# Adding the old accumulator rows on TensorE with an identity product, copied back by ScalarE

## The diff under test

The product of a pair no longer closes its sum; an identity matrix times the tile's old rows in `g_agg` is added to it on TensorE (`sum_before`), and ScalarE copies the closed sum from PSUM back over the old rows (`keep_sum`). `gather_up` and its two calls go from VectorE's program. `sum_before` stands in TensorE's program after the products of both pairs for pair 0, and after `add` of the step before for pair 1.

```diff
@@ sum_rows, TensorE
-                        last = nc.tensor.matmul(acc_ps[:, b, 0:D + HEADS], sel[:, s % 2, b * PAIR + m, :], got[:, q, b * PAIR + m, 0:D + HEADS],
-                                                start=(m == 0), stop=(m == PAIR - 1))
-                    last.then_inc(acc_mm[b], 1)
+                        nc.tensor.matmul(acc_ps[:, b, 0:D + HEADS], sel[:, s % 2, b * PAIR + m, :], got[:, q, b * PAIR + m, 0:D + HEADS],
+                                         start=(m == 0), stop=False)
+
+            def sum_before(g, s, b):
+
+                tile = pe.value_load(slot_tile[0:1, bass.ds(quad_no(g, s) * PAIRS + b, 1)], min_val=0, max_val=NT - 1)
+                pe.wait_ge(acc_ok[1 - b], START + quad_no(g, s) + b)
+                pe.sem_inc(passed_pe, 1)
+                nc.tensor.matmul(acc_ps[:, b, 0:D + HEADS], ident[:], agg[:, bass.ds(tile, 1), :].rearrange("p i f -> p (i f)"),
+                                 start=False, stop=True).then_inc(acc_mm[b], 1)
@@ chunk, TensorE
                     sum_rows(g, s)
+                    sum_before(g, s, 0)
                     if s + 1 < STATES:
                         spread_b(g, c, s + 1)
...
                         add(g - 1, 1 - c, STATES - 1)
+                    sum_before(g, s, 1)
                     target_scores(g, s + 2) if s + 2 < STATES else target_scores(g + 1, s + 2 - STATES)
@@ ScalarE
+            def keep_sum(g, s, b):
+
+                tile = act.value_load(slot_tile[0:1, bass.ds(quad_no(g, s) * PAIRS + b, 1)], min_val=0, max_val=NT - 1)
+                act.wait_ge(acc_mm[b], START + quad_no(g, s) + 1)
+                act.sem_inc(passed_act, 1)
+                nc.scalar.activation(agg[:, bass.ds(tile, 1), :].rearrange("p i f -> p (i f)"), acc_ps[:, b, 0:D + HEADS],
+                                     ACT.Copy).then_inc(acc_ok[b], 1)
@@ chunk, ScalarE
                     exponential(*after(g, s + 1))
+                    keep_sum(g, s, 0)
                     save(g, s)
+                    keep_sum(g, s, 1)
@@ VectorE
-            def gather_up(g, s, b):
-                tile = dve.value_load(slot_tile[0:1, bass.ds(quad_no(g, s) * PAIRS + b, 1)], min_val=0, max_val=NT - 1)
-                dve.wait_ge(acc_mm[b], START + quad_no(g, s) + 1)
-                dve.wait_ge(acc_ok[1 - b], START + quad_no(g, s) + b)
-                here = agg[:, bass.ds(tile, 1), :].rearrange("p i f -> p (i f)")
-                nc.vector.tensor_tensor(here, here, acc_ps[:, b, 0:D + HEADS], ALU.add).then_inc(acc_ok[b], 1)
@@ chunk, VectorE
                     read_out(g, s)
-                    gather_up(g, s, 0)
                     select(*ahead)
-                    gather_up(g, s, 1)
```

More of the change, by code:

```diff
@@ L614, in stage_both @@
             nc, ctx, "m", "b_mm c_mm decay_ok drive_ok scanned hc_ok hc_used saved")
-        (settled, below_in, last_in, drows_in, score_in, consts, zeroed, dve_set, pe_set, act_set, pool_set, code_ok, passed, passed_pool, fin, stored) = sems(
-            nc, ctx, "g", "settled below_in last_in drows_in score_in consts zeroed dve_set pe_set act_set pool_set code_ok passed passed_pool fin stored")
+        (settled, below_in, last_in, drows_in, score_in, consts, zeroed, dve_set, pe_set, act_set, pool_set, code_ok, passed, passed_pool, passed_pe, passed_act, fin, stored) = sems(
+            nc, ctx, "g", "settled below_in last_in drows_in score_in consts zeroed dve_set pe_set act_set pool_set code_ok passed passed_pool passed_pe passed_act fin stored")
         idx_in, got_in = (sems(nc, ctx, "g", " ".join(f"{n}{q}" for q in range(RING))) for n in ("idx_in", "got_in"))
@@ L914, in _ @@
             pe.wait_ge(pick_ok, START + 1)
+            pe.wait_ge(zeroed, START + 3)
             pe.wait_ge(skip_ok, START + 2)
@@ L1101, in _ @@
             exponential(0, 0)
+            act.wait_ge(zeroed, START + 3)
             chunks(act, chunk)
```

## The computation

```python
# graph attention: 4 heads of 64 features, src and tgt of 100,000 edges
e = leaky_relu(s_src[src] + s_tgt[tgt], 0.2)
exp_e = exp(e - max(e))
denom = segment_sum(exp_e, tgt)
agg = segment_sum(proj[src] * (exp_e / (denom[tgt] + 1e-16)), tgt)
# Mamba, beside it: 256 channels, 16 states, over the 6,250 rows in a sorted order
h = dA_t * h + dBx_t        # for each of 16 states
y_t = h @ C_t
```

## The kernel as it stood

| what | value |
|---|---|
| time, median of 3 runs | 4565.53 us (4561.91 to 4566.19) |
| time of the profiled execution | 4561.1 us |
| its span in the trace | 4559.4 us |
| TensorE matmul busy (PE) | 3407.7 us, 75% of the span |
| VectorE busy (DVE) | 3123.6 us, 69% |
| GpSimd busy (POOL) | 1849.9 us, 41% |
| ScalarE busy (ACT) | 1763.4 us, 39% |
| mean granted TensorE clock | 0.867 of full speed |

### Profiler output for the unedited kernel

How to read it: one execution, slowest core, us unless ns; L and a number is a source line. 1 busy time by engine, 2 the same in 40 slices (tenths; PEclk the granted TensorE clock), 3 DMA queues, 4 the chain that set the end, 5 groups by cost and what they waited for, 6 DMA issues and landing times. The chain is left out here.

```text
span 4559.4 us, 74620 instructions
## 1 busy us (share of the span) xinstructions
PE 3407.7 (75%) x16696; PEld 2278.2 (50%) x16697; DVE 3123.6 (69%) x6068; ACT 1763.4 (39%) x3204; POOL 1849.9 (41%) x2243
## 2 busy tenths in 40 slices
PE   7886305777777777777777188888888459999998
PEld 5665303444444444444444155555555336666666
DVE  5665916999999999999999456676666323333333
ACT  3232804555555555555554023222222113333333
POOL 0000045766666666666665224343343212222222
PEclk8888557888998888888998589889899779999999
DMA  2122133444444444444457502112121162222221
GB/s 72 52 65 90 50 88 86 113 107 107 111 115 104 111 106 114 110 106 108 112 108 99 142 25 65 54 44 65 37 61 45 52 198 33 33 32 34 34 32 28
DMA packets 383489, 358.51 MB, mean 79 GB/s; under 512 B 169267, under 2 KB 342965, under 8 KB 382948
## 3 DMA queue, kind: packets, MB, share of 16 engines
q1 hardware_dynamic: 297524, 178.07, 15.8%
q0 software_dynamic: 68944, 161.55, 15.3%
q10 hardware_dynamic: 16704, 15.45, 1.3%
HBM read 281.34 MB, written 73.61 MB: 78 GB/s over the span
## 5 line engine op out<-in xcount | busy, mean ns | idle before, releaser
L751 POOL DMA_INDIRECT g_got<-t_table,g_idx x896 | 995.8, 1111 | 291.7 <-issue 272.3
L874 PE MATMUL g_acc_ps<-g_got,g_sel 128*128 128x260 f32 x1792 | 557.7, 465 | 434.7 <-DVE g_got L1290 245.7
L874 PEld LDWEIGHTS g_acc_ps<-g_got,g_sel 128*128 128x128 f32 x1792 | 388.9, 227 | 578.1 <-issue 513.0
L1223 DVE TENSOR_TENSOR_SCAN m_h<-m_decay,m_state,m_drive 128x448 f32<-128x448 f32 x448 | 511.5, 1150 | 7.1 <-issue 1.2
L2317 PE MATMUL e_h_ps<-e_w,e_xT 128*128 x848 | 401.8, 597 | 29.8 <-SPq L2267 29.8
L838 PE MATMUL m_y_ps<-m_hc,m_ident 128*128 128x448 f32 x896 | 411.8, 585 | 0.9 <-DVE m_hc L1231 0.9
L2340 PE MATMUL e_y_ps<-e_w,e_hT 128*128 x1696 | 383.8, 379 | 0.8 <-DVE e_y L2458 0.8
L1001 ACT ACTIVATE m_decay<-m_dt,m_a_neg 128x448 f32<-128x448 f32 x448 | 273.6, 659 | 156.3 <-DVE m_dt L1202 76.6
L2340 PEld LDWEIGHTS e_y_ps<-e_w,e_hT 128*128 128x128 f32 x1696 | 314.2, 190 | 39.5 <-issue 1.4
L1290 DVE TENSOR_TENSOR g_got<-g_got 128x1024 f32<-128x1024 f32 x224 | 273.6, 1221 | 28.6 <-issue 25.0
L199 POOL DMA_INDIRECT t_xs<-r_xrows,r_rank_i x49 | 47.7, 974 | 599.8 <-DVE r_rank_i L489 585.2
(11 more groups left out here) (418 smaller groups left out, 6893.7 us busy)
## 6 DMA issues: line engine op xcount, KB each, us to landing
g_target<-in_targets SPq DMA_DIRECT2D x448, 128.0 KB
e_w<-in_ffn_W SPq DMA_DIRECT2D x16, 1024.0 KB, 9.7
g_got<-t_table,g_idx POOLq DMA_INDIRECT x896
e_rows<-t_xd ACTq DMA_DIRECT2D x106, 130.0 KB, 2.1
g_idx<-in_edges SPq DMA_DIRECT2D x448, 2.0 KB
t_table<-p_tab SPq DMA_DIRECT2D x14, 462.0 KB, 4.5
p_x<-in_xT SPq DMA_DIRECT2D x14, 448.0 KB, 5.1
t_xnT<-p_xn SPq DMA_DIRECT2D x14, 448.0 KB, 2.7
```

What stands on the lines that cost most here:

```text
L751: nc.gpsimd.indirect_dma_start(out=got[:, q, m, :], out_offset=None, in_=t["table"], in_offset=bass.IndirectOffsetOnAxis(ap=idx[:, q, m, 0 ...
L874: last = nc.tensor.matmul(acc_ps[:, b, 0:D + HEADS], sel[:, s % 2, b * PAIR + m, :], got[:, q, b * PAIR + m, 0:D + HEADS], start=(m == 0), ...
L1223: nc.vector.tensor_tensor_scan(h_t[:, k, :], decay[s % 2][:, k, :], drive[:, k, :], state[:, k, s:s + 1], ALU.mult, ALU.add).then_inc(scan ...
```

## Timing with the edit

New time over old: 1.0528, so slower.

The kernel became slower: 4802.02 us (median of 4 runs, 4796.87 to 4809.24) against 4563.72 us for the kernel before, ratio 1.0528 with a 95% interval of 1.0506 to 1.0551. The span of the profiled execution is 4798.2 us, 238.8 us more.

The account below looks back on a forecast made before the run. VectorE was taken to bound the joined stage. From 4565 us, 198 for the additions taken off VectorE were subtracted and 55 for uneven load added back: about 4422 us, range 4375 to 4490.

Parts of the forecast that it names:

- VectorE bounds the stage, and the change takes up to 198 us off it.: Joined stage: VectorE, busy 387 of 400 us, loses 448 additions, at most 198 us, 0.88 us a step.
- TensorE's sum is 7.2 us a step, level with VectorE's 7.1, and less idling raises the clock.: Joined stage: two added products bring TensorE 1.24 us more a step, onto 6.0; clock rises from 0.9, shaving some.
- I give back 55 us for uneven load.: Steps with output rows: 8 more matmul instructions, 2 us each, make TensorE late and VectorE wait, 0.2 to 0.3 us a step.
- ScalarE gets two copies, each below 0.54 us.: ScalarE in the joined stage: its 4.5 us a step grow to at most 5.6, which fits.
- The loop over the accumulator has other TensorE work between its links, so I expect short waits only.: Product, copy, next product on the accumulator: only short waits expected, no size given.
- The named way to slower: TensorE waits at each identity product for ScalarE's copy behind exponentials and one-hot work: 8.3 us a step; slower overall 0.09.

## Afterwards

### Why the prediction was wrong

The forecast was 4422 us, faster; the kernel took 4802 us, 5.3% slower. **The main cause is the order of TensorE's program around the new wait.** TensorE's sequencer, which takes the program in order and feeds the array, waits for ScalarE's first copy, and only behind that wait reads two tile numbers into registers for the score products. From the passed wait to the first score product it takes about 2.1 us (1221.4 to 1223.55 in one step of the trace). The array has only the 0.60 us of the second identity product to work on and runs dry, and VectorE, which starts its next step with those scores, stands idle. With the two reads alone moved ahead of the wait, and everything else of the change kept, the kernel took 4515.83 us: 286 us less than the change, and 1.2% faster than before.

- **"VectorE bounds the stage, and the change takes up to 198 us off it."** The work did leave VectorE, and it was the bound. But the term was too large. Instructions that follow each other on VectorE overlap, and an addition whose row says 0.42 us held the next one back by less, as this step of the kernel before shows (timeline):

```profile
1228.70 0.42 DVE L1298 TENSOR_TENSOR g_agg<-g_agg,g_acc_ps 128x260 f32 x1
1229.03 0.69 DVE L1247 TENSOR_TENSOR g_sel<-g_count,g_rel 128x512 f32<-128x512 f32 x1
1229.63 0.42 DVE L1298 TENSOR_TENSOR g_agg<-g_agg,g_acc_ps 128x260 f32 x1
1229.98 1.22 DVE L1290 TENSOR_TENSOR g_got<-g_got 128x1024 f32<-128x1024 f32 x1
```

From start to start the two additions took 0.33 and 0.35 us, 0.68 a step, and VectorE's busy time a step fell by as much when the change ran without its wait for the copies (from 7.69 to 7.01 us). Over 224 steps that is about 152 us, not 198. In the change VectorE idles twice that, 1.36 us a step, for the scores alone.

- **"TensorE's sum is 7.2 us a step, level with VectorE's 7.1, and less idling raises the clock."** The sum was on the safe side. With as many products, copies and reads but no wait for the copies (a tile of zeros added in place of the old rows), TensorE was busy 6.4 us a step at a clock of 0.93, and the kernel took 4486.91 us. In the change it was busy 7.65 us a step (1325.9 us in 173 steps) with a clock of 0.87 against 0.89 before: holes stayed, the clock did not rise, and the score products, which now often found an empty array, took 75 ns each, not 39.
- **"I give back 55 us for uneven load."** About the right size, for another reason. Without the wait for the copies the kernel took 4486.91 us, 65 us over the forecast; about 46 of these are the relief of VectorE that was put too high, as said above. VectorE's idle time a step rose there from 0.31 to 0.61 us, about 67 us over 224 steps. But the late TensorE that was forecast for the steps with output rows hardly shows: in 210 steps VectorE waited 8.1 us for scores. It idled 58.0 us in 16 places ahead of its use of scores and gathered rows with no releaser, and a gather that lands late after GpSimd's work for the next chunk would look so; no run tested it.
- **"ScalarE gets two copies, each below 0.54 us."** Right: 0.38 us each, and ScalarE was busy 4.9 us of 9.2. It stood idle 306.9 us in 173 steps ahead of the copies, waiting for the identity products.
- **"The loop over the accumulator has other TensorE work between its links, so I expect short waits only."** This is the step that failed. The array's own wait for a copy was indeed short (67.9 us in 173 steps), and with the reads out of its way the kernel took only 29 us more than without that wait (4515.83 against 4486.91 us). What was missed is the work of the sequencer behind the wait, which appears in no row as busy time and for which the forecast had no term. In the kernel before the same reads were hidden: the sequencer began them at 1225.4 us in one step, and the array had products to work on until the score products started at 1227.7 us. That lead was there to be lost, and a wait shortly ahead of the reads loses it. The Trainium skill says of TensorE's queue ("TensorE: Matmul & The Clock Gate", the table at the head) that it holds 64 entries.
- **The named way to slower**, TensorE waiting for a copy that stands behind the exponentials, with 4630 us, had the right pair of engines and the right wait, but less than a third of the loss (66 of 238 us), and put it down to a copy held up by ScalarE's other work. The trace speaks against that: ahead of 225 of its 346 copies ScalarE stood waiting for the product. How late ScalarE's copy is was not varied by itself. Moving the second identity product behind the scores and projections, with nothing added or left out, took 4513.40 us, the same gain by another way: it too puts the scores' reads ahead of that wait.

One thing stays open. The wait stands on a semaphore instruction that the sequencer executes itself (`pe.sem_inc`, directly ahead of the identity product). No run left that instruction out and let the product carry the wait, so whether the reads behind it would then have been held up is not shown.

Register reads are also not free elsewhere. With all four reads of a step moved to its head, ahead of the products of the pairs, the kernel took 4650.04 us: the idle time before the score products went, and the products of the pairs got 330.4 us of it, 228.7 of them with no releaser.

### What to carry to other kernels

A wait that an engine's sequencer executes, as here, delays everything the sequencer does behind it, register reads and address arithmetic included. It costs little where much queued work follows it at once, and much where the sequencer's own work does. A change that puts a wait into the middle of an in-order program should list the sequencer's work between that wait and the next instruction that another engine needs, and move the reads ahead of it, to a place where the engine has enough queued work to cover them. Here the sign was idle time "by issue" on an engine with a cross-engine wait a few instructions earlier. What an engine is relieved of is better read from start to start in the timeline than from the busy time of the removed group: here 0.68 and not 0.88 us a step. An added product of 0.6 us can be cheap or dear by the sum it keeps open: the same two a step, added to the kernel before, cost 32 us where each closed its sum at once and 105 us where other products came first.

### What the runs showed of the hardware that was not expected

- One register read from on-chip memory on TensorE's sequencer takes 0.30 us itself and, with its register operations, about 0.7 us; in one step each, two took 1.5 us (1221.7 to 1223.2, kernel after) and four 2.7 us (1301.0 to 1303.7, reads at the head of the step). The Trainium skill, "DMA: Bandwidth & Descriptors", section "Latency and other measured facts", gives a floor of about 600 ns for `tensor_load`; the instruction alone is at half of that here, the whole read a little above.
- Twelve small products took 0.45 us when they stood ready in the queue, and 0.88 us when they came from the sequencer to an empty array, both at a granted clock of 1.00. Over 800 to 2400 us one of them took 39 ns in the kernel before, 75 ns in the change, and 54 ns with the two reads ahead of the wait.
- Successive VectorE instructions overlap: one with a row of 0.42 us started the next 0.33 to 0.35 us after its own start.
